# V's bias: from the output bias into the context of each head group

**Trace summary.** The page is one execution under the profiler, slowest core; times in us unless marked ns, Lnnn a source line. Parts: engine busy times, 40 slices in busy tenths (PEclk is TensorE's granted clock), DMA queues, the critical chain, the costliest instruction groups (busy, mean ns, idle before and its releaser), DMA issues.

```text
span 542.9 us, 10125 instructions
## 1 busy us (share of the span) xinstructions
PE 536.2 (99%) x3920; PEld 424.1 (78%) x3920; DVE 375.1 (69%) x721; ACT 286.5 (53%) x514; POOL 296.1 (55%) x266
## 2 busy tenths in 40 slices
PE   8999999999999999999999999999999999999997
PEld 8877888878888888888888888684786758866686
DVE  7999886888656886668898988567633685253332
ACT  5857886977867786687653453035400363023310
POOL 5398798985783757877795249443300433013320
PEclk9999999999999999999999999999999999999999
DMA  8962222274215310229572805600511007100001
GB/s 298 306 236 74 79 80 78 79 223 129 73 46 157 115 59 2 79 99 308 162 267 74 294 21 115 156 0 1 106 50 39 1 1 128 48 21 0 1 19 58
DMA packets 62479, 55.46 MB, mean 102 GB/s; under 512 B 21472, under 2 KB 44256, under 8 KB 62432
## 3 DMA queue, kind: packets, MB, share of 16 engines
q1 hardware_dynamic: 62432, 54.82, 33.4%
HBM read 36.46 MB, written 13.63 MB: 92 GB/s over the span
## 4 chain that ended last, share of the span: by engine, by line
PE 81%; POOL 10%; DVE 5%; issue 2%; ACT 1%; DMA 1%; DVEq 0%; POOLq 0%
PE bank L313 33%; PE bank L522 24%; PE bank L538 15%; POOL q_w L844 2%; POOL q_w L842 2%; POOL probs L835 2%; POOL x_res L858 2%; PE bank L441 2%; PE bank L308 2%; PE bank L451 1%; PE bank L410 1%; DVE q_m L1388 1%; PE bank L362 1%; PE bank L549 1%; POOL reduced L827 1%
## 5 line engine op out<-in xcount | busy, mean ns | idle before, releaser
L313 PE MATMUL bank<-reduced 128*128 128x512 f32 x936 | 223.4, 394 | 0.3 <-DVE ctxT L1332 0.3
L313 PEld LDWEIGHTS bank<-reduced 128*128 128x128 f32 x936 | 172.8, 188 | 38.3 <-issue 1.1
L950 POOL TENSOR_TENSOR f_parts<-fused,f_parts 128x512 fp32r<-128x512 f32 x48 | 62.7, 1306 | 146.8 <-ACT f_parts L1226 146.8
L1208 ACT ACTIVATE gate_parts<-bank,half_gate 128x512 f32<-128x512 f32 x48 | 33.0, 687 | 130.1 <-PE bank L522 121.6
L538 PE MATMUL bank<-reduced,f_parts 128*128 128x512 f32 x360 | 82.8, 390 | 0.0
L538 PEld LDWEIGHTS bank<-reduced,f_parts 128*128 128x128 f32 x360 | 67.4, 188 | 14.0
L522 PE MATMUL bank<-reduced 128*128 128x512 f32 x288 | 67.5, 393 | 0.0
L522 PEld LDWEIGHTS bank<-reduced 128*128 128x128 f32 x288 | 54.1, 188 | 11.8
L1569 DVE SCALAR_TENSOR_TENSOR gate_parts<-gate_parts,bank 128x512 f32<-128x512 f32 x48 | 33.0, 687 | 43.5 <-ACT gate_parts L1208 43.5
L842 POOL TENSOR_TENSOR q_w<-q_w,q_m 128x512 f32<-128x512 f32 x36 | 49.7, 1380 | 7.8 <-DVE q_m L1390 7.8
L835 POOL TENSOR_SCALAR_AFFINE_SELECT probs<-probs 128x1024 f32<-128x1024 f32 x32 | 36.8, 1156 | 31.1 <-ACT probs L1023 31.1
(11 more groups left out here) (136 smaller groups left out, 767.4 us busy)
## 6 DMA issues: line engine op xcount, KB each, us to landing
quantized<-q_w SPq DMA_DIRECT2D x36, 256.0 KB, 3.2
reduced<-quantized SPq DMA_DIRECT2D x12, 512.0 KB, 6.6
memT_sb<-in_memT SPq DMA_DIRECT2D x16, 256.0 KB, 5.0
mem_sb<-in_mem SPq DMA_DIRECT2D x16, 256.0 KB, 6.0
out<-y_sb SPq DMA_DIRECT2D x15, 256.0 KB, 2.0
q_w<-in_gate_w SPq DMA_DIRECT2D x12, 256.0 KB, 3.2
q_w<-in_up_w SPq DMA_DIRECT2D x12, 256.0 KB, 3.2
x_res<-in_x SPq DMA_DIRECT2D x3, 1024.0 KB, 9.3
```

The lines of the kernel that those rows point to most:

```text
L313: ins = pe.matmul(dst, stationary, moving, start=(n == 0), stop=(n == len(pairs) - 1))
L950: pool.tensor_tensor(f_lo[:, f, :], fused[:, f % 2, :], f_hi[:, f, :].bitcast(F32), ALU.subtract).then_inc(f_lo_ready, 1)
```

**Timings so far.**

| what | value |
|---|---|
| time, median of 3 | 544.69 us (544.42 to 544.79) |
| profiled execution: its time, its span | 544.61 us, 542.9 us |
| TensorE busy | 536.2 us, 99% of the span, granted clock 1.0 throughout |
| VectorE, ScalarE, GpSimd busy | 375.1, 286.5, 296.1 us |
| GpSimd busy from 40 to 80 us, from 80 to 130 us | 34.93 us, 42.14 us |
| GpSimd busy from 130 to 180 us, from 180 to 230 us | 31.75 us, 34.20 us |
| chain that ended last, by engine | PE 81%, POOL 10%, DVE 5% |

**Computes.**

```python
x = x + attention(layernorm(x))          # 16 heads, ALiBi, tanh cap at 30, causal
x = x + cross_attention(layernorm(x))    # one head over 128 memory tokens
x = x + ffn(layernorm(x))                # weights rounded to fp8, silu(gate) * up, down

# in attention:
v = split(h @ Wv.T + bv)
ctx = probs @ v                          # each row of probs sums to 1
return ctx @ Wo.T + bo
```

**Modification.** The product of V's bias with Wo goes, with its matmul and its eviction, and `bo_b` holds the loaded output bias alone. ScalarE writes the context's high part with the bias of V as its activation bias. GpSimd adds the same bias to `ctxT` in place, waits for that, and then subtracts as before.

```diff
-            def bias_through():
-                dst, done = take(("BO",), PT_BANK)
-                pe.wait_ge(bv_step, KT)
-                pe.matmul(dst[:], ones[:], ctxT[:], start=True, stop=True).then_inc(done, 1)
...
                     v_proj(g, i, (C_BANK, E_BANK, Q_BANK, K_BANK)[i])
-                    if g == 0 and i == 2:
-                        bias_through()
...
             def low_part(g, hg):
                 m = g * HG + hg
                 pool.wait_ge(ctx_hi, m + 1)
+                pool.tensor_scalar(ctxT[:], ctxT[:], bv_c[:, hg:hg + 1], 1.0, ALU.add, ALU.mult).then_inc(ctx_biased, 1)
+                pool.wait_ge(ctx_biased, m + 1)
                 pool.tensor_tensor(cT_lo[:, hg, :], ctxT[:], cT_hi[:, hg, :].bitcast(F32), ALU.subtract)\
                     .then_inc(ctx_lo, 1)
...
             def add_bo(g, i):
                 pool.wait_ge(xn_ready[0], (g + 1) * GT)
-                if g == 0:
-                    wait_drained(pool, ("BO",))
+                pool.wait_ge(bo_loaded, 16)
...
-                act.activation(cT_hi[:, hg, :], ctxT[:], ACT.Copy).then_inc(ctx_hi, 1)
+                act.activation(cT_hi[:, hg, :], ctxT[:], ACT.Identity, bias=bv_c[:, hg:hg + 1]).then_inc(ctx_hi, 1)
...
-            def bias_out():
-                src = wait_filled(dve, ("BO",))
-                dve.wait_ge(bo_loaded, 16)
-                dve.tensor_tensor(bo_b[:], src[:], bo_b[:], ALU.add).then_inc(drain_sem(("BO",)), 1)
...
-            for k in range(KT):
-                rows = raw[3][:, k * D:(k + 1) * D]
-                if k == 0:
-                    dve.wait_ge(raw_loaded[WO_PART], 16)
-                    dve.tensor_scalar(ctxT[:], rows, bv_c[:, k:k + 1], None, ALU.mult).then_inc(bv_step, 1)
-                else:
-                    dve.wait_ge(bv_step, k)
-                    dve.scalar_tensor_tensor(ctxT[:], rows, bv_c[:, k:k + 1], ctxT[:], ALU.mult, ALU.add)\
-                        .then_inc(bv_step, 1)
...
                         weight_low(WO_PART)
-                        bias_out()
```

More of the change, by code:

```diff
@@ L237, in build @@
         bo_added = sem("bo_added")
-        shift_step, shift_made, bv_step = sem("shift_step"), sem("shift_made"), sem("bv_step")
+        shift_step, shift_made, ctx_biased = sem("shift_step"), sem("shift_made"), sem("ctx_biased")
         memT_loaded = [sem(f"memT_loaded{n}") for n in range(GT)]
```

**Predicted.** TensorE was taken to bound the kernel, with GpSimd setting the pace at its short waits. Four additions of 0.7 us less the 0.87 us product gave +1.9 us, so 546.6 us, range 543.9 to 548.4.

**Effect.** New time over old: 1.0051, so slower.

The changed kernel takes 546.85 us (median of 7 runs, 546.48 to 549.14) against 544.65 us (544.39 to 544.86): 2.2 us more, a ratio of 1.0051 with a 95% interval of 1.0038 to 1.0064. The profiled execution's span grew from 542.9 to 545.1 us, while TensorE's busy time fell from 536.2 to 535.5 us and GpSimd's grew from 296.1 to 308.9 us. TensorE does less and waits more, at the granted clock of before. The changed runs scatter more, three of the seven lie 0.8 to 2.3 us above their median at a granted clock of 0.997 to 1.0, and why stays open, but the lowest of them is still 1.6 us above the highest of the kernel before.

The account below looks back on a forecast made before the run.

Parts of the forecast that it names:

- TensorE sets the pace, but waits on GpSimd's chain where that is full: Whole kernel: TensorE busy 536.2 of 542.9 us; at its short waits, 0.6 us and twice up to 0.3, GpSimd sets the pace.
- Removing the product gains about 0.87 us: At the start, 30.86 us: the bias product leaves TensorE's chain, saving 0.87 us, with little more left from GpSimd's head start.
- The addition takes about 0.7 us with its step, near a one-input cast: GpSimd's in-place 128x512 pass: estimated 0.7 us with semaphore step, near the cast's 0.610 us, not the two-input subtraction's 1.317 us.
- Four of the sixteen additions on the chain, 0.7 us each: Low parts at 44.8, 64.54, 77.90 and 110.23 us: each addition there delays the chain, 4 x 0.7 us.
- The other twelve additions fall into GpSimd's slack: The remaining twelve in-place additions on GpSimd were claimed to add no time.
- Nothing is won back: After the context product at 113.34 us the chain is TensorE alone to about 247 us, so no loss is recovered.
- ScalarE's copy costs what it cost: ScalarE's copy writing the context's high part: with a bias it should cost the same as without.

**Why the kernel became slower, and where the forecast held.**

**The main cause.** GpSimd's in-place addition, sixteen times 0.69 us, is the whole loss: with that pass alone taken out of the changed kernel it took 543.11 us instead of 546.85, and with that pass alone put into the kernel before, 547.61 us instead of 544.78. It costs 3.7 us in the changed kernel; what the change removes is worth 1.7 us by itself (543.10 against 544.78). The pass makes GpSimd's masks and weight slabs late and holds the single buffer `ctxT` longer, and TensorE waits on these.

**TensorE sets the pace, but waits on GpSimd's chain where that is full: right.** TensorE was busy 99% of the span before, and the loss is made of its waits: for ctxT 3.6 us instead of 0.9, for GpSimd's masks 0.9 instead of 0.5. While groups 0 and 1 of the sequences pass, GpSimd masks, rounds weights, adds the output bias and makes low parts with few breaks (87% busy from 40 to 80 us and 84% from 80 to 130 us before), so most of an added pass moves what stands behind it.

**Removing the product gains about 0.87 us: right for the changed kernel, too small for the removal.** The context product of group 0's first step (a step is four heads) starts 0.79 us sooner (33.59 against 34.38), or 0.89 us, if the 0.10 us by which this execution began later is taken off. Taken out alone the product is worth 1.7 us, as GpSimd's earlier start also spares TensorE most of two waits for masks, 0.21 and 0.32 us; some 0.1 us of its trace is a sooner start of the execution, and a few tenths are not accounted for. The forecast took it that ScalarE's copy would hold this head start back; the removal alone shows that it reaches TensorE, and in the changed kernel the added passes use it up: those two waits are 0.29 and 0.58 us.

**The addition takes about 0.7 us with its step, near a one-input cast: near, but low.** It has a median of 0.692 us and 0.07 us of semaphore step behind it, against 1.29 us for the two-input subtraction of the same size. The Trainium skill, GPSIMD Engine Reference, Engine selection, says that operations with two inputs take about twice VectorE's time on GpSimd and those with one run roughly at line rate; the trace agrees as far as the ratio on GpSimd goes, 1.285 / 0.692 = 1.9 (medians). What it costs in the queue is more than both: where it stands right behind a mask, the subtraction starts 0.90 to 0.94 us later after the start of that mask than in the kernel before.

**Four of the sixteen additions on the chain, 0.7 us each: the four right, the sum by luck.** From the start of group 0 to step 2 of group 1 TensorE's delay goes from -0.79 to +1.96 us, 2.75 us against the 2.8 forecast. But the first addition brings only 0.28 us of it, the next two 1.64 us by 103 us, and the fourth 0.83 us at 113 us. The first moved its subtraction by 0.93 us against TensorE; then the subtraction, the output-bias additions and the slab behind it took 6.40 us up to the next mask where they had taken 7.07, and why they ran quicker is open. The large piece has a road that the forecast did not name: VectorE prepares a slab of weights only after GpSimd has rounded the one two before it, so at 87.08 us, 1.11 us later than before, it is behind, normalises the context behind that slab, and frees the context's PSUM bank so late that the products with Wo, which take that bank, start after a wait of 1.45 us. In the kernel before they followed without a wait.

**The other twelve additions fall into GpSimd's slack: the step that failed.** Two do not. In groups 2 and 3 GpSimd has idle time in all, but step 0's low part comes between the two masks of step 2, late, and VectorE may not write the single ctxT before it is done. Before, ctxT was ready 0.50 us ahead of TensorE in group 2 (179.68 against 180.18 us) and 0.68 us in group 3 (246.57 against 247.25 us). The addition moves the subtraction by 0.91 us in both, and ctxT comes 0.41 and 0.22 us too late. TensorE's delay grows there from +1.98 to +2.45 and from +2.42 to +2.71 us, 0.76 us in all where the forecast had none. With the pass run behind the release of ctxT on another tile (545.18 us), TensorE shows no wait at either place. The Trainium skill, Perfetto Trace Analysis, Optimization Strategy, reads a gap that repeats on the engine that should be full as a possible lack of buffers for the next tile; the trace agrees, with 1.48, 0.41 and 0.22 us in front of the same context product of groups 1, 2 and 3.

**Nothing is won back: wrong by 0.5 us.** Between 258 and 269 us the delay falls from 2.70 to 2.22 us; TensorE's wait of 0.32 us for ctxT ahead of the FFN products is no longer there. The chain of the kernel before runs over VectorE there, from 247.36 us to these products at 267.03, so TensorE had some room. So the sum that held is -0.79 + 2.75 + 0.76 - 0.5 = +2.2 us, where +1.9 was forecast: the time came out close because the two steps missed nearly cancel, and because four additions that each move GpSimd by about 0.9 us came through as 2.75 us. That closeness is luck; that GpSimd's pass outweighs the product removed is not.

**ScalarE's copy costs what it cost: wrong in size, without effect alone.** The forecast gave no reason for it. The copy takes 0.714 us with the bias column against 0.622 us. The Trainium skill, ScalarE: Activation LUTs, What ACT_TABLE_LOAD costs, has an activation take some 93 ns more for each operand that is a column with one value per partition; the trace agrees, with 92 ns. With the product removed and no pass on GpSimd, the time is the same with the bias and without (543.11 and 543.10 us).

**Settled and open.** That the pass is the cause is shown both ways, taken out and put in alone. That of its 3.7 us some 2.1 come through GpSimd's queue and 1.7 through the hold on ctxT rests on one kernel, with the pass behind the release, in which it was slightly shorter and ran 14 times. The two parts do not add up singly: the product removed alone gives -1.7 us and the pass added alone +2.8 us, +1.1 together, where +2.2 was measured. Part of the removal's gain is a head start of GpSimd, which the pass spends, and the pass alone, which added a constant, was 70 ns shorter; how the difference divides was not tried.

**What to carry to other kernels.**

Work moved out of a one-time prologue into every step is dear when it lands between a producer and the release of a single buffer, even on an engine that is 55% busy: look at what is waiting behind it at each step, not at its total. Before calling the later repeats free, read in the timeline how early the buffer was ready at each of them: 0.5 us of margin is no slack for an addition that moves what follows by 0.9 us. Count an added instruction from the start of one neighbour to the start of the next, and not by its duration alone. A small job at the start can be worth more than its own duration on the fullest engine, if it stands ahead of a full engine's queue.

**What the runs showed of the hardware that was not expected.**

An operand with one value per partition comes with more time on both engines: ScalarE's 128x512 copy takes 0.714 us with a bias column and 0.622 us without (its function also changes, from Copy to Identity), and GpSimd's one-input pass of the same shape 0.692 us with a column and 0.623 us with a constant (medians). And GpSimd's one-input pass of 0.692 us, put between a mask and a subtraction, moves the subtraction by 0.90 to 0.94 us, start to start.
